# Cross-attention over a long context on eight cores: separate rings for even and odd context blocks, later gate pieces, paired comparisons, weights in longer runs

**Trace summary.** One profiled execution on the slowest core, in us unless ns is written; L12 is line 12 of the kernel. 1 busy time (PEld: TensorE's weight loads), 2 busy tenths in 40 slices (PEclk: granted clock), 3 DMA queues, 4 the chain that ended last, 5 costly groups with the idle time before them and its releaser, 6 DMA issues.

```text
span 309.4 us, 4169 instructions; the slowest of 8 cores (303.1 to 309.4 us)
## 1 busy us (share of the span) xinstructions
PE 279.1 (90%) x1510; PEld 214.0 (69%) x1510; DVE 166.5 (54%) x280; ACT 173.6 (56%) x309; POOL 28.7 (9%) x41
## 2 busy tenths in 40 slices
PE   6878829899699999999999999997889899969895
PEld 6866717677477777777777776774559789759562
DVE  2087434364335865865544765842012695985593
ACT  2173246666365857975854965866913738480232
POOL 1033103003004102103002100000000000000000
PEclk9799778999899999999999999999999988999999
DMA  4999999999976699999977668428799900000000
GB/s 130 276 313 339 323 330 319 349 205 253 298 248 205 203 254 308 295 329 308 307 244 230 213 212 270 144 81 281 207 307 323 343 3 0 0 2 0 2 0 34
DMA packets 23508, 65.65 MB, mean 212 GB/s; under 512 B 1568, under 2 KB 4272, under 8 KB 23488
## 3 DMA queue, kind: packets, MB, share of 16 engines
q1 hardware_dynamic: 23488, 65.39, 68.2%
HBM read 65.12 MB, written 0.26 MB: 211 GB/s over the span
## 4 chain that ended last, share of the span: by engine, by line
PE 67%; DMA 15%; DVE 7%; SPq 5%; issue 2%; ACT 2%; POOL 0%; DVEq 0%
PE bank L405 24%; DMA mlp_raw<-gate_t 10%; PE bank L339 6%; PE bank L382 5%; DMA ctx_raw<-ctx 5%; PE bank L384 5%; PE bank L383 5%; PE bank L473 5%; PE bank L394 4%; PE bank L564 2%; PE bank L487 2%; SPq L212 1%; PE bank L461 1%; ACT tern L655 1%; PE bank L451 1%
## 5 line engine op out<-in xcount | busy, mean ns | idle before, releaser
L405 PE MATMUL bank<-ctx_raw,pT 128*128 128x384 f32 x256 | 89.6, 494 | 3.6 <-ACT pT L641 3.6
L405 PEld LDWEIGHTS bank<-ctx_raw,pT 128*128 128x128 f32 x256 | 48.2, 193 | 32.3 <-ACT pT L641 4.4
L790 DVE TENSOR_TENSOR ctxT_lo<-bank,ctxT_hi 128x512 fp32r<-128x512 f32 x48 | 30.3, 684 | 34.3 <-ACT ctxT_hi L614 34.3
L382 PE MATMUL bank<-ctxT_hi,qk_hi 128*128 128x512 f32 x96 | 40.8, 425 | 1.5 <-DVE qk_lo L797 1.5
L305 POOL TENSOR_SCALAR bias<-mask_s 128x512 bf16<-128x512 uint8 x32 | 26.4, 840 | 144.8 <-DMA mask_s<-mask 110.8
L384 PE MATMUL bank<-ctxT_hi,qk_lo 128*128 128x512 f32 x96 | 37.7, 393 | 0.0
L641 ACT COPY pT<-bank 128x512 f32<-128x512 f32 x32 | 18.6, 583 | 29.2 <-PE bank L394 29.0
L802 DVE TENSOR_TENSOR ctxT_odd_lo<-ctxT_raw,ctxT_hi 128x1536 fp32r<-128x1536 f32 x16 | 29.7, 1855 | 9.6 <-ACT ctxT_hi L635 9.6
L655 ACT ACTIVATE tern<-mlp_raw 128x1024 fp8e4<-128x1024 f32 x24 | 25.2, 1051 | 16.3 <-DMA mlp_raw<-gate_t 16.3
L635 ACT CAST ctxT_hi<-ctxT_raw 128x1536 fp32r<-128x1536 f32 x16 | 23.6, 1477 | 14.2 <-PE bank L384 8.3
L841 DVE SCALAR_TENSOR_TENSOR tern<-mlp_raw,half_mean,tern 128x1024 fp8e4<-128x1024 f32 x24 | 30.4, 1279 | 0.0
(11 more groups left out here) (130 smaller groups left out, 339.6 us busy)
## 6 DMA issues: line engine op xcount, KB each, us to landing
ctx_raw<-ctx SPq DMA_DIRECT2D x32, 768.0 KB, 8.1
ctxT_raw<-ctx_t SPq DMA_DIRECT2D x16, 768.0 KB, 8.3
mlp_raw<-gate_t SPq DMA_DIRECT2D x8, 512.0 KB, 14.6
mlp_raw<-up_t SPq DMA_DIRECT2D x8, 512.0 KB, 9.0
mlp_raw<-down_t SPq DMA_DIRECT2D x8, 512.0 KB, 5.8
mask_s<-mask SPq DMA_DIRECT2D x8, 256.0 KB, 8.5
wq_s<-wq SPq DMA_DIRECT2D x1, 2048.0 KB, 11.9
wk_s<-wkv SPq DMA_DIRECT2D x1, 2048.0 KB, 18.1
```

The lines of the kernel that those rows point to most:

```text
L382: mm(to, qk_hi[:, k, b, :], ctxT_hi[:, s % 2, k, :], start=(k == 0), stop=False)
L405: last = mm(to, pT[:, s % 2, t * P:(t + 1) * P], ctx_raw[:, s % RAW, t, :], start=(q == 0 and t == 0), stop=(q == NQ - 1 and t == KT - 1))
L790: tt(ctxT_lo[:, k, :], ctxT_bank[k][:], f32(ctxT_hi[:, 0, k, :]), ALU.subtract).then_inc(ctxT_lo_done, 1)
```

**Starting point.**

| what | value |
|---|---|
| time, median of 3 runs (range) | 312.24 us (311.92 to 313.65) |
| profiled execution, its own time | 311.18 us |
| span of its slowest core (all cores) | 309.4 us (303.1 to 309.4) |
| TensorE busy | 279.1 us, 90% |
| VectorE / ScalarE / GpSimd busy | 166.5 / 173.6 / 28.7 us |
| moved by transfers | 65.65 MB, 212 GB/s over the span |
| size of one load: context block / turned block / ternary piece | 768 / 768 / 512 KB (0.79 / 0.79 / 0.52 MB) |
| chain of waits: TensorE / transfers / VectorE / SyncE | 67% / 15% / 7% / 5% |

**Reference program.**

```python
def xattn(x, context, mask, W_q, W_k, W_v, W_o, b_o):      # x (8,128,512), context (8,2048,384)
    q = (x @ W_q).reshape(b, n, 8, 64)
    k = (context @ W_k).reshape(b, j, 8, 64)
    v = (context @ W_v).reshape(b, j, 8, 64)
    sim = einsum('bihd,bjhd->bhij', q, k) * 64 ** -0.5
    sim = where(mask[:, None, None, :], sim, -finfo.max)
    out = einsum('bhij,bjhd->bihd', softmax(sim), v).reshape(b, n, 512)
    return out @ W_o + b_o
def attn(h, Wq, Wkv, Wo): ...     # 16 heads of 64; attends over the 8 batches at each position
def ffn(x, w_gate, w_up, w_down): # ternary weights, 8-bit activations
    wq = lambda w: clip(round(w / mean(abs(w))), -1, 1) * mean(abs(w))
    gate, up = silu(aq(x) @ wq(w_gate).T), aq(x) @ wq(w_up).T      # 512 -> 2048
    return aq(gate * up) @ wq(w_down).T
x = x + xattn(layernorm(x), ctx, mask, ...)
x = x + attn(layernorm(x), ...)
x = x + ffn(layernorm(x), ...)
```

**Patch.** The ring of ten context buffers becomes two rings, 3 buffers for odd blocks and 5 for even ones. An even block n is issued at step n-4, an odd one at step n+1 (it is first read at step n+5); at the start the order is 0, turned 1, 2, turned 3, 4, 6, 1, mask 1. Gate pieces are loaded from step 5 instead of step 1, up pieces at steps 17 to 24, the first four down pieces at steps 30 and 31 and the last four behind wv and wo. The absolute sums follow two or three steps after the loads; signs and comparisons of gate and up come two in a step instead of one. Buffers of later weights move with the freed places. On the host wq, wk, the turned context and the ternary weights are laid out so that each partition reads one longer run.

```diff
--- before.py
+++ after.py
@@ -30,7 +30,7 @@
 KT = QK // P
 STEPS = B * NQ
 LAG_T, LAG_V = 4, 5
-RAW, PROBS, BIASES = 10, 6, 6
+ODDS, EVENS, PROBS, BIASES = 3, 5, 6, 6
 PIECES = 8
 PIECE = D * F // P // PIECES
@@ -96,7 +96,7 @@
         ctxT_lo = at("ctxT_lo", 12, CK, QK, dt=F32R)
         ctxT_raw = at("ctxT_raw", 18, 2, CK, QK)
         ctxT_odd_lo = at("ctxT_odd_lo", 18, 2, CK, QK, dt=F32R)
-        ctx_raw = at("ctx_raw", 30, RAW, KT, CD)
+        ctx_raw = at("ctx_raw", 30, ODDS + EVENS, KT, CD)
         probs = at("probs", 90, PROBS, QK)
         pT = at("pT", 104, 2, QK)
         bias = at("bias", 108, BIASES, QK, dt=BF16)
@@ -108,7 +108,7 @@
         mlp_raw = at("mlp_raw", 143.5, PIECES, PIECE)
         tern = at("tern", 175.5, 3, PIECES * PIECE, dt=FP8)
-        wq_s = at("wq_s", 175.5, DK, D)
+        wq_s = at("wq_s", 175.5, DK, DK, P)
         wk_s = at("wk_s", 183.5, DK, CD)
         xn = at("xn", 189.5, D)
         xnT = at("xnT", 191.5, DK, P)
@@ -119,13 +119,13 @@
         wv_s = at("wv_s", 16, CK, D)
         wo_s = at("wo_s", 22, DK, D)
         wq2_s = at("wq2_s", 0, DK, INNER2)
-        wk2_s = at("wk2_s", 42, DK, INNER2)
-        wv2_s = at("wv2_s", 58, DK, INNER2)
+        wk2_s = at("wk2_s", 54, DK, INNER2)
+        wv2_s = at("wv2_s", 70, DK, INNER2)
         wv2_hi = at("wv2_hi", 126, DK, INNER2, dt=F32R)
-        wv2_lo = at("wv2_lo", 58, DK, INNER2, dt=F32R)
-        wo2_s = at("wo2_s", 74, OK, D)
+        wv2_lo = at("wv2_lo", 70, DK, INNER2, dt=F32R)
+        wo2_s = at("wo2_s", 38, OK, D)
         wo2_hi = at("wo2_hi", 14, OK, D, dt=F32R)
-        wo2_lo = at("wo2_lo", 74, OK, D, dt=F32R)
+        wo2_lo = at("wo2_lo", 38, OK, D, dt=F32R)
         oT = at("oT", 108, DK, P)
         xn2 = at("xn2", 110, D)
         xn2T = at("xn2T", 112, DK, P)
@@ -133,7 +133,7 @@
         xn2T_lo = at("xn2T_lo", 106, DK, P, dt=F32R)
         qT2 = at("qT2", 30, OK, P)
         kT2 = at("kT2", 34, OK, P)
-        v2 = at("v2", 38, INNER2)
+        v2 = at("v2", 86, INNER2)
         p2 = at("p2", 90, 4, QK)
         pT2 = at("pT2", 100, 4, QK)
         oT2_hi = at("oT2_hi", 118, OK, P, dt=F32R)
@@ -165,7 +165,7 @@
         (ident_in_done, const_in, x_in, bo_in, wv_in, wo_in, wq2_in, wk2_in, wv2_in, wo2_in, y_out) = sems(
             "ident_in_done const_in x_in bo_in wv_in wo_in wq2_in wk2_in wv2_in wo2_in y_out")
-        ctx_in = sems(" ".join(f"ctx_in{i}" for i in range(RAW)))
+        ctx_in = sems(" ".join(f"ctx_in{i}" for i in range(ODDS + EVENS)))
         wq_in = sems("wq_in0 wq_in1 wq_in2 wq_in3")
         ctxT_in = sems("ctxT_in0 ctxT_in1")
         wk_in = sems("wk_in0 wk_in1")
@@ -192,12 +192,19 @@
         def quarter(s):
             return s // NQ, s % NQ
-        ABS_STEP = [3 + i for i in range(PIECES)] + [16 + i for i in range(PIECES)] + [STEPS - 1 + (i + 1) // 2 for i in range(PIECES)]
-        MEAN_STEP = [11, 24]
-        SIGN_STEP = [MEAN_STEP[w] + i for w in range(2) for i in range(PIECES)]
+        def slot(n):
+            return n // 2 % ODDS if n % 2 else ODDS + n // 2 % EVENS
+        def landed(n):
+            return 16 * (n // 2 // (ODDS if n % 2 else EVENS)) + 16
+        LOAD_STEP = [5 + i for i in range(PIECES)] + [17 + i for i in range(PIECES)] + [30 + i // 2 for i in range(4)] + [STEPS + 1] * 4
+        ABS_STEP = [7 + i for i in range(PIECES)] + [20 + i for i in range(PIECES)] + [STEPS + 1 + i // 2 for i in range(PIECES)]
+        MEAN_STEP = [15, 28]
+        SIGN_STEP = [MEAN_STEP[w] + i // 2 for w in range(2) for i in range(PIECES)]
         COMPARE_STEP = [s + 1 for s in SIGN_STEP]
         BIAS_LEAD = 3
@@ -207,16 +214,17 @@
         def _(sp):
             def load_ctx(n):
                 b, q = quarter(n)
-                if n >= RAW:
-                    sp.wait_ge(u_ps, n - RAW + 1)
-                sp.dma_start(ctx_raw[:, n % RAW], ctx[b, q * QK:(q + 1) * QK, :].rearrange("(p t) d -> p t d", t=KT)
-                             ).then_inc(ctx_in[n % RAW], 16)
+                ring = 2 * (ODDS if n % 2 else EVENS)
+                if n >= ring:
+                    sp.wait_ge(u_ps, n - ring + 1)
+                sp.dma_start(ctx_raw[:, slot(n)], ctx[b, q * QK:(q + 1) * QK, :].rearrange("(p t) d -> p t d", t=KT)
+                             ).then_inc(ctx_in[slot(n)], 16)
             def load_turned(n):
                 b, q = quarter(n)
                 if n >= 4:
                     sp.wait_ge(score_ps, n - 3)
-                sp.dma_start(ctxT_raw[:, n // 2 % 2], ctx_t[b, q // 2].rearrange("(k p) j -> p k j", p=P)).then_inc(ctxT_in[n // 2 % 2], 16)
+                sp.dma_start(ctxT_raw[:, n // 2 % 2], ctx_t[b, q // 2].rearrange("p (k j) -> p k j", k=CK)).then_inc(ctxT_in[n // 2 % 2], 16)
             def load_mask(b):
                 if b >= 2:
@@ -227,14 +235,7 @@
                 w, i = f // PIECES, f % PIECES
                 if w:
                     sp.wait_ge(tern_done, f - PIECES + 1)
-                if w < 2:
-                    weight, c = (gate_t, up_t)[w], i % 2 * PIECE
-                    piece = weight[i // 2 * P:(i // 2 + 1) * P, c:c + PIECE]
-                    sp.dma_start(mlp_raw[:, i], piece).then_inc(mlp_in[i], 16)
-                else:
-                    k = PIECE // D
-                    piece = down_t[i * k * P:(i + 1) * k * P, :].rearrange("(k p) n -> p k n", p=P)
-                    sp.dma_start(mlp_raw[:, i].rearrange("p (k n) -> p k n", k=k), piece).then_inc(mlp_in[i], 16)
+                sp.dma_start(mlp_raw[:, i], (gate_t, up_t, down_t)[w][i]).then_inc(mlp_in[i], 16)
             def rows(w):
                 return w.rearrange("(k p) n -> p k n", p=P)
@@ -242,47 +243,46 @@
             sp.dma_start(x_s[:], x).then_inc(x_in, 16)
             sp.dma_start(ident[:], ident_in).then_inc(ident_in_done, 16)
             for m in range(DK):
-                sp.dma_start(wq_s[:, :, m * P:(m + 1) * P], rows(wq[:, m * P:(m + 1) * P])).then_inc(wq_in[m], 16)
+                sp.dma_start(wq_s[:, m], wq[m].rearrange("p (k n) -> p k n", k=DK)).then_inc(wq_in[m], 16)
             for half in range(2):
-                sp.dma_start(wk_s[:, 2 * half:2 * half + 2], rows(wk_t[half * 2 * P:(half + 1) * 2 * P, :])).then_inc(wk_in[half], 16)
+                sp.dma_start(wk_s[:, 2 * half:2 * half + 2], wk_t[half].rearrange("p (k n) -> p k n", k=2)).then_inc(wk_in[half], 16)
             load_ctx(0)
             load_mask(0)
             load_turned(1)
             load_ctx(2)
-            load_ctx(1)
             load_turned(3)
-            load_mask(1)
             sp.dma_start(onehot_f[0:QL, :], onehot_in).then_inc(const_in, 16)
             sp.dma_start(apart_f[0:QL, :], apart_in).then_inc(const_in, 16)
             sp.dma_start(bo_s[:], bo.broadcast_to([P, D])).then_inc(bo_in, 16)
             load_ctx(4)
-            load_ctx(3)
-            for s in range(STEPS):
+            load_ctx(6)
+            load_ctx(1)
+            load_mask(1)
+            for s in range(STEPS + 1):
                 if s % 2 and s + 4 < STEPS:
                     load_turned(s + 4)
-                if s < 5:
-                    load_ctx((6, 5, 8, 7, 9)[s])
-                if RAW <= s + 5 < STEPS:
-                    load_ctx(s + 5)
-                for f in range(PIECES):
-                    if s == ABS_STEP[f] - 2:
-                        load_mlp(f)
-                if s % NQ == 2 and 1 < s // NQ + 2 < B:
+                if s == 2:
+                    load_ctx(8)
+                if s % 2 == 0 and 6 <= s and s + 4 < STEPS:
+                    load_ctx(s + 4)
+                if s % 2 == 0 and 4 <= s:
+                    load_ctx(s - 1)
+                if s % NQ == 3 and 1 < s // NQ + 2 < B:
                     load_mask(s // NQ + 2)
-                for f in range(PIECES, 3 * PIECES):
-                    if s == COMPARE_STEP[f - PIECES] + 1:
+                for f in range(3 * PIECES):
+                    if s == LOAD_STEP[f]:
                         load_mlp(f)
             sp.wait_ge(score_ps, STEPS)
             sp.dma_start(wv_s[:], rows(wv)).then_inc(wv_in, 16)
             sp.dma_start(wo_s[:], rows(wo)).then_inc(wo_in, 16)
-            for f in range(3 * PIECES - 2, 3 * PIECES):
+            for f in range(3 * PIECES - 4, 3 * PIECES):
                 load_mlp(f)
             sp.dma_start(wq2_s[:], rows(wq2)).then_inc(wq2_in, 16)
-            sp.wait_ge(u_ps, 25)
+            sp.wait_ge(u_ps, 27)
             sp.dma_start(wk2_s[:], rows(wkv2[:, 0:INNER2])).then_inc(wk2_in, 16)
-            sp.wait_ge(u_ps, 28)
+            sp.wait_ge(u_ps, 29)
             sp.dma_start(wv2_s[:], rows(wkv2[:, INNER2:2 * INNER2])).then_inc(wv2_in, 16)
-            sp.wait_ge(u_ps, 30)
+            sp.wait_ge(u_ps, 31)
             sp.dma_start(wo2_s[:], rows(wo2)).then_inc(wo2_in, 16)
             sp.wait_ge(y_done, 1)
             sp.dma_start(out, y_s[:]).then_inc(y_out, 16)
@@ -332,11 +332,11 @@
             def turn_context(s, k):
```

(24 more changed lines are left out.)

**Predicted.** TensorE was taken to bound the kernel from 83 to 207 us, with the gain ahead of that. Sum: -11.94 + 2 - 1 + 1.5 = -9.4, about 302.5; with the weights' head start 302 us, range 297 to 307.

**Effect.** Run time went down by 3.1%.

| what | before | after |
|---|---|---|
| time, median (range) | 312.08 us (311.29 to 313.65) | 302.57 us (302.0 to 303.05) |
| ratio, 95% interval | | 0.9689 (0.9653 to 0.9726) |
| span of the slowest core / fastest core in the profile | 309.4 / 303.1 us | 300.2 / 291.7 us |
| transfer packets, bytes | 23508, 65.65 MB | 16596, 65.65 MB |

The experiments ran on another chip, where one die was often slowed by a lower clock; numbers come from runs and cores without that, which leaves one timed run for four of the six kernels. The kernel before took 310.39 to 315.39 us there (median 313.87, 1.8 us more than here) and the changed kernel was not timed there, so differences from 302.57 us may be off by some 2 us.

What follows compares the result with a forecast made beforehand.

Steps and rivals of the forecast that it cites:

- the four waits of TensorE: Ahead of 83 us: idle 2.44, 5.93, 1.07 and 2.50 us, together 11.94; all to go but some 2 us.
- the clock: Early stretch, clock at 0.82: twelve turns took 2.82 and 2.77 us against 1.47; of 2.6 us lost, 1 counted as gain.
- its way to slower: Steps 15-19, 28-32: paired signs and comparisons overload ScalarE and VectorE; early waits only move to step 7; 316 us, slower 0.05.
- The steady stage: From 83 to 207 us: TensorE busy 123.73 of 124.00 us; no gain possible, since no matmul is removed.
- Block 4: Early loads: about 1.0 MB less ahead of it, at 321 GB/s 3 us, so TensorE's wait of 2.44 us should go.
- The first exponentials: TensorE's wait of 5.93 us: turned block 5 has 0.79 MB less ahead, 2.4 us; some 2 us stay.
- The later waits: TensorE's waits of 1.07 and 2.50 us for transposed probabilities: both go and need not come back.
- The end of the attention: From 207 to 239 us: four down pieces follow wv and wo, 3.8 MB at 330 GB/s, 11.5 us; 1.5 us charged.
- The longer runs: Longer runs of the first weights: nothing to 1 us, left out of the sum.

**Why the prediction was right in sum and wrong in its parts.**

The time was forecast as 302 us and came out at 302.57, from 312.08. That it came so near is in part luck, since errors cancel. Of the four waits of TensorE that were to go, all but 2 us, on the slowest core before, 5.49 us stayed, so they gave 6.45 instead of 9.94 us. Two new waits of 1.33 and 1.08 us were in no term. Against that the clock gave 3.0 us instead of 1, the end, charged with 1.5 us, got no longer, and 2.0 us came from a late start of that core which the change does not explain (it began to fold the queries at 14.09 us, the slowest core after at 12.07). Together that is 9.0 of the 9.2 us of span. The sum itself has a slip: -9.44 from 312.24 is 302.8, not 302.5, and the 0.5 us then taken off for the weights had just been left out.

**Main cause.** The time fell because the first attend, and on the slowest core the waits right behind it, no longer stand behind loads that are not needed yet; the longer runs have to come with that. In the first 70 us the transfer engines were nearly full on the slowest core before (share 0.94, 284 GB/s up to 71.8 us), and the first attend stood behind them. The changed order lets the same work be reached with fewer bytes, since gate pieces and odd blocks now come behind. The first attend began with 11.9 MB moved (258 GB/s x 46.26 us) instead of 14.8 (291 x 50.86), and block 10 was turned with 17.2 MB (261 x 65.86) instead of 20.4 (284 x 71.81). On the slowest core the first attend moved from 50.9 to 46.3 us, and the stretch from it to the output projection shrank from 180.1 to 175.8 us, where waits of 1.07 and 2.50 us and 1.7 us of a slow sixth attend went and the 1.08 us came: -4.6 and -4.3 of the 9.2 us of span. The late start is within the 4.6; a core that began at 12.17 us before had a longer wait instead (8.25 us for the first exponentials) and attended first at 52.4. On six of the eight cores before the stretch was 175.4 to 177.3 us, so there the gain is almost all ahead of the first attend.

No part does it alone. On another chip, where the kernel before took 313.87 us in the median, the parts were undone or made one by one. With the gate pieces put back early the kernel took 306.8 and 307.9 us, with the odd blocks put back early 308.5, and with both orders kept and the short runs put back 307.5 and 309.2. In the kernel before, the longer runs alone gave 310.74 us, and the new schedule of the pieces alone left the slowest core where it was (313.95 us): ScalarE waited 10.6 us for gate pieces from 70 to 132 us, so these waits only moved, which the forecast had named as its way to slower. What each part costs when taken out (4.3 to 5.4, 5.9, and 5.0 to 6.6 us for the longer runs) adds up to more than the 9.5 us that all bring, and not all of it lies where the part acts: on the slowest cores, up to the first attend, from there to the output projection and behind it, the early gate pieces cost 4.3, 0 and 0.6 us, the early odd blocks 3.3, 0 and 3.3, the short runs -0.3, 1.7 and 4.2.

**The steady stage** was said to be bound by TensorE and to give nothing. Right: from first attend to output projection all eight cores after take the same 175.8 us.

**Block 4** was to come 3 us earlier and its wait of 2.44 us to go, since 1.0 MB no longer stands ahead of it: block 1 and mask 1 (block 3, named there too, stood behind it before as well). It came 1.7 us earlier on the slowest core (31.94 to 30.25), 1.29 us of the wait stayed, and block 2 got a wait of 1.33 us. The step that failed is the rate: 321 GB/s was taken from the stretch behind 31 us, and the pace of all the other bytes as unchanged. The slowest core got 264 GB/s in the first 31 us before and 253 after; by that, the 7.7 MB up to block 4 (253 x 30.25) take 1.3 us longer. On the faster core of each pair, with 295 to 307 GB/s, block 4 was turned at 27.3 to 29.4 us without a wait.

**The first exponentials** were to keep 2 of 5.93 us of wait, as turned block 5 has 0.79 MB less ahead of it, 2.4 us; 5.93 less 2.4 is 3.5, so 1.5 us were struck off without a reason. They kept 4.20. Turned block 5 can be issued only when the second step has been scored, at 26.95 us, and then stood behind blocks 6 and 1; ScalarE waited 5.4 us for it. With block 5 issued ahead of these two the first attend of the slower cores came at 40.5 to 42.7 us, but on the slowest core ScalarE waited 6.6 us for the next turned block and the time stayed at 303.26. As long as SyncE issues all loads in order, it must either wait with an unfilled queue or put other blocks ahead; a second issuing engine or a third buffer for turned blocks was not tried.

**The later waits** of 1.07 and 2.50 us went, as forecast, and the clock gave back more than the 1 us counted: the turns of block 4 took 1.53 instead of 2.82 us (granted clock 1.00, that is 2.4 GHz, instead of 0.50, 1.2 GHz) and the sixth attend 2.74 instead of 4.44 (1.00 instead of 0.64 in the mean), 3.0 us together, both right behind a wait that had shrunk or gone. The turns of block 6, behind the 4.20 us, still took 2.77 at 0.50, and the granted clock from 31 to 43 us stayed low (0.82 before, 0.79 after); from 43 to 60 us it rose from 0.82 to 0.94.

**The end of the attention** was charged 1.5 us for late down pieces. No core after waited for one, and the stretch behind the output projection took 74.8 instead of 75.2 us on the slowest cores. But the V weights of the second attention, which stand behind the last down pieces in SyncE's list, now kept ScalarE waiting 1.9 us (1.0 to 3.2 on the eight cores; at most 0.5 before), in no term of the forecast. Another cost came with the new schedule, whose paired signs and comparisons the forecast had held against itself as overload: ScalarE waits 4.7 us for the mean of the up weights, as it did before, but now owes two signs a step behind it, and TensorE waits 1.08 us for transposed probabilities at 192.97 us. A wait of this size (1.08 to 1.12 us) stands there on all eight cores after and on all eight with the new schedule alone, and on none before. With only the longer runs in the kernel before, two cores took 174.4 us from first attend to output projection, against the 175.8: about 1.4 us. That the pairing, and not the later steps of the schedule, is the reason is a reading of traces, as no run undid it by itself.

**The longer runs** were left out of the sum, as nothing to 1 us at the start. At the start that holds: TensorE began to fold the queries at 12.07 us, and on six of eight cores before at 11.9 to 12.3; the 14.09 of the slowest core before was not the layout's doing, since two cores of a kernel with the longer runs (the one with block 5 first) began at 13.9 and 14.1. The step that failed is that nothing was counted later: with short runs put back the kernel took 307.5 and 309.2 us, and 4.2 us of it lay behind the output projection on the slowest core, where ScalarE waited 4.9 instead of 1.9 us for the V weights of the second attention. The gain at the front stays only if the end, which is full of transfers too (319 to 335 GB/s from 200 to 230 us on the slowest core after), can follow.

What stays open: why the halves of a pair are served so unequally, why the V weights land later when a part of the change is undone, and how much of the gain each part would have on a chip whose pairs are served equally.

**What to carry to other kernels.**

Where transfers run full, ask of every load how many bytes stand ahead of it and who needs them first; putting 3.2 MB of loads behind the first ten steps, together with longer runs, brought 9.5 us of 312, and each part of the change looked like half of the gain when it was undone. Count with the rate of the slowest core in that very stretch, and look at all cores: a mean or a fast core hides the one that sets the time, and a late start of the slowest core can pass for a gain. An in-order issuer that waits for a buffer stops every load behind it, so moving one urgent load ahead can cost the next one as much.

**What the runs showed of the hardware.**

The two cores of a pair (0 and 1, and so on) drew nearly the same sum in all four pairs of a kernel (within 2.2% where the queue was kept filled), however unequally it was split. In the first 31 us the pairs drew 522 to 526 GB/s before, split evenly (264 and 258, 260 and 265), and 545 to 557 after, split unevenly (295 and 253, 307 and 250). On the chip of the experiments it was 498 to 511 with short runs and 536 to 546 with long ones where the queue was kept filled. There the halves lay at most 27 GB/s apart with the short runs (241 and 268) and at least 42 with the long (247 and 289), up to 76 (235 and 311). Which core is the faster one is not fixed: core 5 of that chip got 296 GB/s with the gate pieces early and 243 with the odd blocks early. The Trainium skill, HBM Reference, section Specifications (TRN2), says that the two cores of a domain share its bandwidth and that each gets about its share of 358 GB/s when both stream; the sharing agrees with these sums, the equal halves do not, and the measurement decides. With the longer runs the extra rate thus went to one core of each pair, and the slower one, which sets the time, had 247 to 253 GB/s where before it had 257 to 260.
